# Flamingo block with two-layer gated attention and routed FFN: TensorE's fill matmuls set to zero

**Profile.** How to read it: one execution, slowest core, us unless ns; L and a number is a source line. 1 busy time by engine, 2 the same in 40 slices (tenths; PEclk the granted TensorE clock), 3 DMA queues, 4 the chain that set the end, 5 groups by cost and what they waited for, 6 DMA issues and landing times. The chain is left out here.

```text
span 544.4 us, 17280 instructions
## 1 busy us (share of the span) xinstructions
PE 436.6 (80%) x7134; PEld 350.0 (64%) x7134; DVE 390.6 (72%) x1010; ACT 312.6 (57%) x616; POOL 227.9 (42%) x457
## 2 busy tenths in 40 slices
PE   1687587737998778794998988889897759999995
PEld 1466464436998778553877777776676536777754
DVE  3678487663767677496897989897786667777732
ACT  2496667344567777667807070644977645566430
POOL 4458855390004344893020103133467226553333
PEclk9998799957999999997999999999999999999998
DMA  6921000000002233002000000002110000000010
GB/s 201 231 71 31 21 0 2 0 1 1 5 5 71 68 105 83 4 1 78 3 2 2 2 3 4 1 2 56 34 47 1 2 0 21 19 20 21 21 39 20
DMA packets 21646, 17.72 MB, mean 33 GB/s; under 512 B 1888, under 2 KB 18656, under 8 KB 21312
## 3 DMA queue, kind: packets, MB, share of 16 engines
q1 hardware_dynamic: 21568, 16.62, 11.4%
HBM read 14.51 MB, written 2.10 MB: 31 GB/s over the span
## 5 line engine op out<-in xcount | busy, mean ns | idle before, releaser
L557 ACT ACTIVATE region_a<-banks 64x512 f32<-64x512 f32 (+2 forms) x74 | 64.2, 949 | 79.2 <-PE banks L1387 57.6
L531 POOL TENSOR_TENSOR region_a<-region_h 128x512 f32<-128x512 f32 x32 | 40.0, 1268 | 43.8 <-DVE region_h L1100 43.6
L499 POOL COPY region_r<-region_x 32x256 f32<-32x256 f32 x64 | 25.2, 394 | 70.7 <-PE banks L1298 67.8
L1387 PE MATMUL banks<-shared,region_x 128*128 128x128 bf16 x256 | 44.7, 219 | 6.4 <-DVE region_a L996 4.8
L1017 DVE TENSOR_TENSOR region_t<-banks,prob 64x512 f32<-64x512 f32 x64 | 44.0, 688 | 4.2 <-PE banks L1409 2.9
L540 POOL TENSOR_TENSOR x_res<-x_res,w_att 128x128 f32<-128x128 f32 x32 | 14.5, 455 | 74.8 <-DVE w_att L1027 74.3
L1387 PE MATMUL banks<-shared,region_r 128*128 128x128 bf16 x256 | 44.7, 219 | 0.0
L1387 PE MATMUL banks<-shared,region_a 128*128 128x128 bf16 x256 | 44.7, 219 | 0.0
L557 ACT ACTIVATE region_h<-banks 128x512 f32<-128x512 f32 (+2 forms) x40 | 29.5, 771 | 17.1 <-PE banks L1509 9.2
L1298 PE MATMUL banks<-region_h,region_r 64*64 64x64 f32 x1024 | 37.8, 217 | 1.8 <-issue 1.8
L1100 DVE SCALAR_TENSOR_TENSOR region_h<-banks,region_h 128x512 f32<-128x512 f32 x32 | 22.1, 691 | 21.7 <-PE banks L1480 13.3
(11 more groups left out here) (212 smaller groups left out, 1264.8 us busy)
## 6 DMA issues: line engine op xcount, KB each, us to landing
x_res<-in_x SPq DMA_DIRECT2D x8, 256.0 KB, 8.6
region_h<-in_ctx SPq DMA_DIRECT2D x8, 256.0 KB, 4.1
region_a<-in_w_down_router SPq DMA_DIRECT2D x16, 128.0 KB, 2.9
region_t<-in_ctx SPq DMA_DIRECT2D x8, 256.0 KB, 2.9
out_x<-x_res SPq DMA_DIRECT2D x8, 256.0 KB, 2.3
region_h<-in_b_up SPq DMA_DIRECT2D x2, 512.0 KB, 7.9
region_h<-in_a_up SPq DMA_DIRECT2D x2, 512.0 KB, 10.8
region_t<-in_a_down SPq DMA_DIRECT2D x8, 128.0 KB, 2.8
```

The source lines that it names most:

```text
L499: pool.tensor_copy(dst, src).then_inc(xbd_pool, 1)
L531: pool.tensor_tensor(h_s(k)[:, part], h1_s[:, part], h2_s[:, part], ALU.add).then_inc(ff["h"], 1)
L557: return act.activation(dst, src, ACT.Copy)
L1387: ins = pe.matmul(banks[:, v % 4, oi * 128:(oi + 1) * 128], part[i][:, tb, 4 * v + oi, :], ohT, start=(i == 0), stop=(i == 2))
```

**Starting point.**

| | us |
|---|---|
| median of 3 runs (lowest, highest) | 547.62 (544.31, 548.95) |
| the profiled execution's own time | 546.43 |
| its span in the profile | 544.4 |
| TensorE matmul busy | 436.6 (80%) |
| TensorE weight load busy | 350.0 (64%) |
| VectorE busy | 390.6 (72%) |
| ScalarE busy | 312.6 (57%) |
| GpSimd busy | 227.9 (42%) |

**Task.**

```python
def kmoe(x_flat, W_router, A, B, scale, bias, d_in1, d_in2, d_out1, d_out2, top_k):
    logits = x_flat @ W_router.T
    vals, idx = jax.lax.top_k(logits, top_k)
    probs = jax.nn.softmax(vals, axis=-1)
    xs = x_flat.reshape(-1, d_in1, d_in2)
    Ag = A[idx]
    Bg = B[idx]
    Y = jnp.einsum('nkoi,nij,nkpj->nkop', Ag, xs, Bg)
    out = jnp.einsum('nkop,nk->nop', Y, probs).reshape(-1, d_out1 * d_out2)
    return out * scale + bias
...
x = x + tanh(g_xattn[0]) * L0_xattn(layernorm(x), ctx)      # causal attention
x = x + tanh(g_ffn[0])   * L0_ffn(layernorm(x))             # kmoe up, gelu, kmoe down
x = x + tanh(g_xattn[1]) * L1_xattn(layernorm(x), ctx)
x = x + tanh(g_ffn[1])   * L1_ffn(layernorm(x))             # gated LoRA experts
```

**Modification.** All five counts of fill matmuls become zero; before, they sum to 74 matmuls, with the 12 of `KEEP_TAIL` issued twice. The waits beside the calls stay.

```diff
-KEEP_UP, KEEP_UP2, KEEP_DOWN, KEEP_DOWN2 = 12, 8, 20, 10
-KEEP_TAIL = 12
+KEEP_UP, KEEP_UP2, KEEP_DOWN, KEEP_DOWN2 = 0, 0, 0, 0
+KEEP_TAIL = 0
```

**Effect.** Slower: a run takes 0.62% more time than it did.

| | before | all fills at zero |
|---|---|---|
| median, us (lowest, highest; 22 runs each) | 548.86 (544.31, 556.67) | 551.07 (548.71, 557.37) |
| ratio to the kernel before, 95% interval | | 1.0062 [1.0037, 1.0087] |
| span of the profiled execution, us | 544.4 | 553.1 |
| mean granted TensorE clock in it | 0.959 | 0.929 |

The kernel became 0.6% slower. The ratio compares the means without the one execution of each kernel that was over 1.5% above its fastest; these means differ by 3.4 us, the medians of all 22 by 2.2 us. The profiled execution of the changed kernel (555.1 us) was slower than 17 of its 22, that of the kernel before (546.43 us) faster than its median, so the two profiles lie further apart, 8.7 us, than the kernels do.

A forecast was written before the change was run, and what follows sets the result against it. The prediction took TensorE's waits for VectorE and ScalarE around both routes, and its granted clock, as deciding. Gains of 2.6 us minus 1.4 us of clock loss made 1.2 us less: 546.4 us, range 543.0 to 550.0.

The forecast's parts named there:

- Two fills of 12 queue ahead of real work; their removal frees 2.2 us: Up route, around the seventh stripe's router logits: removal lets VectorE's routing chain start earlier; up to 2.5 us, counted as 2.2.
- In the up gather 0.6 us of that is lost to the clock, 0.3 us gained ahead of it: Up gather: the fill of 8 outlasts the probabilities' copy, 0.3 us gained; a later clock rise costs 0.6 us.
- The down route's fills hide in waits, so they free nothing: Ahead of the down gather: the fills of 20 and 10 hide almost wholly behind the awaited copy; 0.1 us gained.
- The down gather loses 0.8 us, as the clock rises 1 to 3 us later: Start of the down gather: a gap of about a microsecond ahead delays the clock's rise, costing 0.8 us.
- The way to the slow side that the prediction named: Both gathers: half clock some 8 us longer, losing 4 us in each, 553.0 us; called unlikely, without its own chance.
- What can be lost is an earlier rise of the clock at the start of the two gathers: Both gathers: the clock may rise 1 to 3 us later, each microsecond costing about half; 1.4 us together.
- The range of 543 to 550 us: Whole kernel's time: 543.0 to 550.0 us around a likeliest 546.4, with chance 0.88 of staying within 1%.

**Why the prediction was wrong.**

The main cause of the measured slowdown (medians of 551.07 against 548.86 us, ratio 1.0062): without the fills TensorE's granted clock falls to half more often in three idle gaps 70 to 130 us behind the down gather, in the third and fourth block of the down experts and in the second attention, code that the change does not touch; estimated from eight traces, this costs 2.2 us. With 24 fill matmuls put into each of these gaps and the fills of both routes still out, the kernel went from 1.0059 [1.0030, 1.0088] to 0.9978 [0.9951, 1.0005] of the kernel before, side by side on one chip. With the gaps filled, putting the route fills back changed nothing that can be measured (0.9996 [0.9962, 1.0031] with them, 0.9987 [0.9952, 1.0022] without).

The points of the prediction, one by one:

- *Two fills of 12 queue ahead of real work; their removal frees 2.2 us.* Right. In all seven traces without them the router logits ran through and the chain behind them started 2.3 us earlier than in the first trace of the kernel before.
- *In the up gather 0.6 us of that is lost to the clock, 0.3 us gained ahead of it.* The sum was near, the base was not: the trace of before was an execution whose up gather got its clock late. Three other traces with those fills were 1.4 to 1.5 us faster there. Over all traces the up route gains 1.7 us (against that first trace, 2.74 us faster in the mean of seven traces without the fills around the logits, and 1.06 us in the mean of four with them, itself among them), where the prediction's terms make 1.9.
- *The down route's fills hide in waits, so they free nothing.* Right: the gather starts right behind the probabilities' copy with and without them.
- *The down gather loses 0.8 us, as the clock rises 1 to 3 us later.* Right mechanism, size too small: the gather runs its first 2.9 to 4.3 us at half clock in the six traces without the down fills, and 0 to 1.4 us in the five with them. The first lose 1.1 to 2.2 us there, mean 1.95, the others 0.0 to 1.4, mean 0.5. The term is 1.4 us. The way to the slow side that the prediction named, 8 us more at half clock in each gather and 553.0 us, did not come.
- *What can be lost is an earlier rise of the clock at the start of the two gathers.* This step failed: it put the loss behind the gathers at nothing, without a reason. The down gather's 1.4 us alone lie inside the up route's gain of 1.7. What turned the sign came later: in the three late gaps the traces without the down fills lose 4.5, 4.5, 2.9 and 0.0 us, mean 3.0, those with them 3.1 and three times 0.0, mean 0.8. The term that was missing is 2.2 us, an estimate from the eight traces without late fills.
- The sum: -1.7 + 1.4 + 2.2 = 1.9 us slower. A fourth term belongs to it, and its cause is open: from 428 us to the end, the five traces with no route fills lose 4.7, 0.0, -0.1, 1.5 and 1.6 us (the last two with the late gaps filled), the six with some or all of them 0.0 to 0.3. That is about 1.4 us more in the mean, and 3.3 in all. Measured were 2.2 us by the medians of the first comparison, 3.4 by its ratio, and 3.4 by medians (551.1 against 547.67) in a later one. On another chip, where the kernel before took 551.41 us, the difference did not show (1.0015 [0.9972, 1.0058]).
- *The range of 543 to 550 us.* It stood on a median of three runs, 547.62; over 22 runs the kernel before has 548.86. That is 1.2 of the 4.7 us by which the prediction missed.

The prediction looked at the clock where the fills stood, and took one profile as the kernel's habit. The gap ahead of the first d2 (the second group of matmuls) of the third down expert block is 1.96 us long in the trace before and 1.97 us after, and the clock fell behind it in one of them only; the unchanged kernel, traced again, fell in two of these gaps too, at 1.5 us each. A gap of that kind is a risk that a trace may happen not to show. The Trainium skill ("TensorE: Matmul & The Clock Gate", section "HAM oscillation — how this bites in real kernels") describes a kernel whose waits of about 3 to 5 us between bursts of matmuls send the clock down, so that each next burst starts slow. The traces agree in the effect, 0.83 of full clock over 330 to 340 us where the other trace has 1.00, but here gaps of 1.96 to 1.99 us were enough in some executions.

The length does not tell which of these gaps falls; the traces show what does. In each trace all changes of the granted clock lie on one even grid of instants, which sits differently against the program from execution to execution. In the eight traces without late fills, the ten late gaps that fell (1.96 to 1.99 us long) began 0.0 to 1.3 us behind an instant of that grid; the fourteen that did not (1.96 to 2.00 us) began 1.5 to 3.3 us behind one. The down gather sets this place: its clock rises at such an instant, the gather has by then run 2.9 to 4.3 us without the down fills and at most 1.4 us with them (or started at full clock), so that a different share of its work is still to come, and from 275 to 330 us the traces differ by 0.0 us. So the gap of the third block began 2.2 to 2.6 us behind an instant in all four traces with the down fills, and none fell; without them it began 0.5, 0.7 and 0.0 us behind one, and fell, or 3.1, and did not.

What is shown and what is not: that late dips cost the time, and that fills in those gaps take it back, is shown by the runs. That it is the down route's fills which matter rests on the traces, and on the run with only the up fills removed, 0.9964 [0.9922, 1.0007]; the run with only the down fills removed, 1.0001 [0.9965, 1.0037], did not show a slowdown by itself, though its trace lost 6.3 us in the two places. That the gaps fall more often without the fills because the program then meets the clock's steps at another place is read from these eight traces alone; no run shifted the program and changed nothing else. Why kernels with no route fills also lose time behind 428 us stays open.

**What to carry to other kernels.**

Before fill matmuls are taken out or put in, separate those that queue ahead of ready work from those in idle gaps: the first cost nearly their length (2.3 of 2.5 us here), the second cost nothing here and can hold the clock: the down gather ran at most its first 1.4 us at half clock with them, 2.9 to 4.3 us without. A stretch at half clock can come far behind the place that was edited, so look for every idle gap of TensorE that a dense stretch follows, and take several traces before calling a gap harmless. For this kernel, leaving out the up fills alone (0.9964), or only the two fills of 12 around the logits (0.9960), or filling the late gaps instead of the routes (0.9978, and 0.9987 when repeated on another chip) came out no slower than the kernel before; every interval reaches 1, so none is shown to be faster.

**What the runs showed of the hardware that was not expected.**

The same kernel gets different clocks from execution to execution: the mean granted clock of the kernel before ran from 0.926 to 0.962 in 23 runs on one chip, with times between 544.5 and 555.19 us and a median of 547.67; on two other chips its median was 551.41 and 550.83 us. The Trainium skill ("TensorE: Matmul & The Clock Gate", section "What's actually happening") says of the ramp at a kernel's start that the count of slow matmuls of one and the same kernel varies from run to run, and puts the penalty under 1% of a typical kernel. The traces agree for the part from 5 to 116 us, ahead of the change, where they differ by at most 3.6 us, 0.7% of the span. The runs add that the same kernel also differs far behind its start: the two traces of the kernel before by 3.1 us in three gaps of 2 us, more than the 1.7 us that the up route gains.

Idle gaps of TensorE as short as 1.96 us can bring the clock to half (ten of 24 in the eight traces without late fills), and which ones do goes with where the program meets the instants at which the clock changes.

A shorter program need not be a less busy one: with 74 matmuls left out, TensorE's busy time in the profile went from 436.6 to 443.0 us, since matmuls at half clock take longer (between 260 and 262 us, in the down gather, 32 matmul records at a clock of 0.80 in the changed kernel and 40 at 1.00 in the kernel before).
